# A language-model block on eight cores: folded embedding projection, own order per engine, casting transfers

## The chip, the cores and the metric

The kernel runs on the 8 cores of one Trainium2 chip. Each core takes one sequence of 256 tokens with all the weights, and the cores exchange nothing. The metric is the device time of the slowest core in microseconds (us). A core has four engines that compute, each with an instruction stream of its own: TensorE (PE), VectorE (DVE), ScalarE (ACT) and GpSimd (POOL); SyncE (SP) issues transfers. They wait for each other by semaphores only. PE's clock has two levels, 1.2 and 2.4 GHz; the profile's "granted clock" is its mean share of the higher one.

## What is computed

```python
h = (emb[x] @ W + b) * sqrt(512)             # x: (8, 256) token numbers, emb: (12500, 75)
n = layernorm(h)
q, k, v = n @ Wq.T, n @ Wk.T, n @ Wv.T       # 16 heads; q1, q2, k1, k2 of 16, v of 32
p1, p2 = softmax(q1 @ k1.T / 4), softmax(q2 @ k2.T / 4)
attn = p1 @ v - lam * (p2 @ v)               # lam from four vectors of 16
attn = attn * rsqrt(mean(attn**2) + 1e-5) * subln * (1 - lam_init)
h = h + attn @ Wo.T
xq = quant(layernorm(h))                     # to 255 levels per token, scaled back
x1, x3 = split(xq @ w13.T)                   # 1408 each
inner = rmsnorm(relu(x1)**2 * x3) * norm_w
h = h + quant(inner) @ w2.T
```

All of it is in float32.

## The kernel before

A core's 256 tokens are two tiles of 128. 16 heads and 2 tiles make 32 units of work in the attention, two units a pair, 16 pairs. The program is a list of jobs, each a kind and a number (`("S", 3)`), that `schedule()` writes out by hand and puts into `SCHEDULE` (L104). All engines walk the same list in the same order, and each does its own part of a job: with `MAX` DVE finds the maximum of a unit's scores, with `EXP` ACT takes the exponentials. A job that an engine has to wait for thus holds all that is behind it on that engine, and no engine's order can differ from the others'.

- **Front.** SP asks for the token numbers, W and b; POOL gathers the vectors of the embedding (L356). After both gathers SP asks for wq, wk and wv, 1 MB each, and behind them for eight small transfers: four vectors for lam and four copies of subln. PE warms up (L684, 18 multiplications of the identity), turns the gathered vectors (VT, L689) and multiplies by W (EM, L694). ACT copies h, DVE takes its statistics and normalises it (LN, L517 to L527), PE turns it (XT, L698).
- **q and k.** QK multiplies 4 chunks of wq and wk by x_t, 64 fp32 instructions (L705). ACT and DVE split the results into a rounded part and the rest (L424, L426, L531, L534). SP writes these parts to a scratch in DRAM (`store_parts`) and reads them back in another arrangement (`load_q`, `load_k`), three parts stacked over 96 partitions, so that one fp32r matmul gives the scores of a head.
- **Attention.** Per pair: two S (L722), two MAX (L548), four EXP (ACT L439), the reciprocal of the sums RS (DVE L553), the ratio RT (L557), two MIX that put p1 and -lam p2 together (L564), four turns DT (PE L728), their copy (ACT L444), and eight instructions of AV (L741). Three pairs of probabilities have room at a time (`SLOTS` is 6). V (L712) runs between the first pairs. A half tile later come the norm (L571 to L586 on DVE, a pow on POOL, L364), turns (L750) and the output projection WO (L756).
- **Weights of the FFN.** w13 comes in six pieces and w2 in four. Each is split into a high part in fp32r, by casts on ACT and DVE (jobs FS and F2, L498, L641, L503, L646), and a low part, by subtraction on POOL (FL and F3, L384, L389). PE multiplies by both.
- **FFN.** L1 to L3 normalise and quantise (L589 to L603), U1 and U3 multiply by the two halves of w13 (L774, L775), G1 to GA do the gate, I1 and I2 the norm and quantisation, IT turns, DN multiplies by w2 (L790, L791), Y adds to h (L649), and SP stores.

Of the kernel before, what the change touches and what calls it, by code (L numbers as in the profile page):

```python
# [15 lines left out]
T, D, E = 256, 512, 75  # L16
H, HD = 16, 16
# [8 lines left out]
SR = 3 * VD  # L26
# [10 lines left out]
WARM_UPS = [9, 10, 3]  # L37
KEEP_UPS = 4
BUSY_PAIRS = (0, 7, 8, 10, 13, 14, 15)
SLOTS = 6  # L40
IQ_HALVES = [(0, 6), (6, KF)]
W2_PIECES = [(0, 3), (3, 6), (6, 9), (9, KF)]

VAR, RSTD, AMAX, SCALE, INV, MS, RMS, AMAX2, SCALE2, INV2 = range(10)

def schedule():
    jobs = [("WU", 0), ("VT", 0), ("EM", 0), ("EM", 1), ("WU", 1), ("LN", 0), ("LN", 1), ("XT", 0), ("XT", 1)]
    jobs += [("QK", 0), ("LM", 0), ("QK", 1), ("FS", 0), ("FS", 1), ("QK", 2), ("FS", 2), ("FS", 3), ("QK", 3), ("LM", 1)]
    jobs += [("FL", n) for n in range(4)]

    middle = {  # L60
        7: [("N1", (0, 0))], 8: [("N2", (0, 0))], 9: [("N3", (0, 0))], 10: [("AC", (0, 0))],
        11: [("NS", (0, 1)), ("N2", (0, 1))], 12: [("N3", (0, 1))], 13: [("AC", (0, 1))],
    }
    end = {
# [5 lines left out]
    }  # L70
    jobs += [("S", 0)]
    for t in range(PAIRS + 3):
        units = [u for u in (2 * t, 2 * t + 1) if u < UNITS]
        mixed = 1 <= t <= PAIRS
        jobs += [("S", u + 1) for u in units if u + 1 < UNITS]
        if units:
            jobs += [("MAX", units[0])]
        if mixed:
            jobs += [("RS", t - 1)]
        if units:  # L80
            jobs += [("MAX", units[1])]
        jobs += middle.get(t, [])
        if mixed:
            jobs += [("RT", t - 1), ("MIX", t - 1)]
        jobs += [("EXP", u) for u in units]
        if 2 <= t < PAIRS + 2:
            jobs += [("DT", t - 2)]
# [13 lines left out]
    return jobs  # L101
# [718 lines left out]
```

## Time and profile before

| | |
|---|---|
| runs | 168.61, 168.77, 170.73 us; median 168.77 |
| profiled execution | span 168.7 us on core 7, the slowest; the others 163.9 to 167.5 |
| PE, DVE, ACT, POOL busy | 133.6, 114.8, 76.5, 61.5 us |
| granted clock, core 7 | 0.818 in the mean |
| transfers | 13878 packets, 19.73 MB |
| first exponential | starts at 44.81 us |
| last probabilities mixed | 107.4 us |
| first FFN matmul on the chain | 128.29 us |
| last matmul, then Y | 165.44 us |

The page's times are of one execution on one core. A busy engine is not always the one that sets the end; that is what the chain of waits shows: it goes back from the last instruction to what released it, and so on to the start. A duration in the chain is the part of an instruction, or of several in a row (x8), that the chain passes through.

### The profile page before, as it was taken

The numbers are of one execution on the slowest core, as the hardware profiler recorded it, in microseconds if no ns is written. First come the engines' busy times: TensorE is split into PE (matmuls) and PEld (weight loads), VectorE is DVE, ScalarE is ACT, GpSimd is POOL, SyncE is SP. The second block draws the span as 40 slices with busy tenths as digits, with TensorE's granted clock in tenths as the row PEclk, the third lists the DMA queues.
The fourth block names the chain that finished last, engine by engine and source line by source line (L and its number), as shares of the span: only waits on it lengthen the run. The fifth ranks groups of instructions, "written<-read, shape, count | busy, mean of one in ns | idle before, by whom it ended". The sixth has DMA issues, their size and how long they took to land.

```text
span 168.7 us, 1931 instructions; the slowest of 8 cores (163.9 to 168.7 us)
## 1 busy us (share of the span) xinstructions
PE 133.6 (79%) x592; PEld 101.5 (60%) x592; DVE 114.8 (68%) x209; ACT 76.5 (45%) x213; POOL 61.5 (36%) x43
## 2 busy tenths in 40 slices
PE   6697899208399999796699997909959969959892
PEld 6475688105045588574566966907526858848680
DVE  4971122299852999999984999995635956997301
ACT  3022112310353999694393957604051455582500
POOL 4311000399300000579256430581921976431000
PEclk9959999975957999965555898555678999996999
DMA  2189979399766999899920000000000000000011
GB/s 37 27 232 205 340 227 354 153 199 269 172 147 135 252 310 293 196 273 231 393 92 0 6 0 0 0 0 0 0 0 4 0 0 2 0 0 0 0 66 62
DMA packets 13878, 19.73 MB, mean 117 GB/s; under 512 B 2064, under 2 KB 7312, under 8 KB 13868
## 3 DMA queue, kind: packets, MB, share of 16 engines
q1 hardware_dynamic: 13708, 19.33, 40.9%
q0 software_dynamic: 160, 0.27, 0.8%
q8 instruction: 5, 0.08, 0.2%
q14 instruction: 5, 0.04, 0.1%
HBM read 16.98 MB, written 2.62 MB: 116 GB/s over the span
## 4 chain that ended last, share of the span: by engine, by line
DVE 34%; PE 33%; DMA 15%; ACT 5%; issue 5%; POOL 5%; SPq 0%; DVEq 0%; ACTq 0%
DMA wqkv<-wk_t 7%; DMA qk_parts<-qk_parts_sb 6%; DVE probs L564 6%; DVE neg_max L548 5%; DVE neg_lam L544 5%; DVE attn L586 5%; PE bank L712 5%; PE bank L756 4%; PE bank L741 4%; PE bank L790 4%; DVE ratio L557 3%; PE bank L791 3%; POOL rms L364 2%; PE bank L722 2%; PE bank L728 2%
## 5 line engine op out<-in xcount | busy, mean ns | idle before, releaser
L439 ACT ACTIVATE probs<-bank,neg_max 128x256 f32<-128x256 f32 x64 | 29.6, 480 | 23.5 <-DVE neg_max L548 23.2
L384 POOL TENSOR_TENSOR w_lo<-w_raw,w_hi 128x1024 fp32r<-128x1024 f32 (+1 forms) x12 | 26.0, 2185 | 31.6 <-ACT w_hi L498 31.6
L722 PE MATMUL bank<-k_stack,q_stack 96*128 96x512 f32 x32 | 17.8, 622 | 11.8 <-DMA k_stack<-qk_parts 7.8
L548 DVE TENSOR_REDUCE neg_max<-bank 128x2 f32<-128x512 f32 x32 | 21.5, 681 | 8.1 <-PE bank L722 8.1
L741 PEld LDWEIGHTS bank<-v,d_t 128*128 128x128 f32 x128 | 20.9, 246 | 0.2 <-issue 0.2
L741 PE MATMUL bank<-v,d_t 128*128 128x32 f32 x128 | 20.5, 311 | 0.0
L774 PE MATMUL bank<-w_lo,q_t 128*128 128x512 f32 (+1 forms) x48 | 19.9, 414 | 0.0
L775 PE MATMUL bank<-w_hi,q_t 128*128 128x512 f32 (+1 forms) x48 | 18.3, 381 | 0.0
L722 PEld LDWEIGHTS bank<-k_stack,q_stack 96*128 96x128 f32 x32 | 7.1, 237 | 18.6 <-issue 10.4
L564 DVE SCALAR_TENSOR_TENSOR probs<-probs,ratio 128x256 f32<-128x256 f32 x32 | 17.6, 592 | 0.6
L728 PE MATMUL bank<-ident,probs 128*128 128x128 f32 x64 | 13.0, 336 | 5.0 <-DVE probs L564 3.9
L705 PE MATMUL bank<-x_t,wqkv 128*128 128x256 f32 x64 | 14.3, 382 | 1.3 <-ACT x_t L418 0.7
L728 PEld LDWEIGHTS bank<-ident,probs 128*128 128x128 f32 x64 | 9.0, 168 | 9.5 <-issue 4.6
L705 PEld LDWEIGHTS bank<-x_t,wqkv 128*128 128x128 f32 x64 | 12.0, 190 | 3.5 <-DMA wqkv<-wk_t 1.0
L756 PE MATMUL bank<-wo,a_t 128*128 128x512 f32 x16 | 13.3, 966 | 0.6 <-ACT a_t L455 0.6
L439 ACT ACTIVATION_READ_ACCUMULATOR probs<-bank,neg_max 128x1 f32 x64 | 13.6, 212 | 0.0
L389 POOL TENSOR_TENSOR w_lo<-w_raw,w_hi 128x1536 fp32r<-128x1536 f32 (+1 forms) x4 | 12.8, 3190 | 1.0 <-DVE w_hi L646 1.0
L712 PE MATMUL bank<-wqkv,x_t 128*128 128x512 f32 x16 | 11.4, 871 | 0.0
L774 PEld LDWEIGHTS bank<-w_lo,q_t 128*128 128x128 f32 x48 | 9.6, 199 | 2.5 <-issue 1.0
L364 POOL TENSOR_TENSOR rms<-ssq,minus_half 128x8 f32<-128x8 f32 x4 | 7.4, 1852 | 8.9 <-DVE ssq L580 8.9
L775 PEld LDWEIGHTS bank<-w_hi,q_t 128*128 128x128 f32 x48 | 9.3, 194 | 2.2 <-issue 0.8
L444 ACT ACTIVATE d_t<-bank 128x512 f32<-128x512 f32 x16 | 9.8, 611 | 1.4 <-PE bank L728 1.4
(122 smaller groups left out, 222.0 us busy)
## 6 DMA issues: line engine op xcount, KB each, us to landing
w_raw<-w_t SPq DMA_DIRECT2D x4, 1024.0 KB, 11.0
w_raw<-w_t SPq DMA_DIRECT2D x5, 768.0 KB, 13.3
qk_parts<-qk_parts_sb SPq DMA_DIRECT2D x4, 512.0 KB, 6.3
k_stack<-qk_parts SPq DMA_DIRECT2D x24, 64.0 KB, 2.8
q_stack<-qk_parts SPq DMA_DIRECT2D x21, 64.0 KB, 4.1
wqkv<-wq_t SPq DMA_DIRECT2D x1, 1024.0 KB, 7.6
wqkv<-wk_t SPq DMA_DIRECT2D x1, 1024.0 KB, 11.0
wqkv<-wv_t SPq DMA_DIRECT2D x1, 1024.0 KB, 13.5
```

Of the source, the lines that this page charges most:

```text
L384: pool.tensor_tensor(w13_part(w13_lo, n), w13_part(w13_raw, n), w13_part(w13_hi, n).bitcast(F32), ALU.subtract).then_inc(w13_lo_ok, 1)
L439: activation(probs[:, n % SLOTS, a, :], b[0][:, a * T:(a + 1) * T], ACT.Exp, bias=neg_max[:, n, a:a + 1], accum_out=sums[:, n, a:a + 1]).t ...
L548: vec.tensor_reduce(neg_max[:, n, :], b[0][:, :].rearrange("p (a t) -> p a t", a=2), AX.X, ALU.max, negate=True).then_inc(max_ok, 1)
L564: vec.scalar_tensor_tensor(out=p1, in0=p2, scalar=ratio[:, u:u + 1], in1=p1, op0=ALU.mult, op1=ALU.add).then_inc(mixed_ok, 1)
L705: last = matmul(b[a][:, 0:T], wqkv[:, a, k, n * P:(n + 1) * P], x_t[:, k, :], start=(k == 0), stop=(k == KD - 1))
L712: last = matmul(b[0][:, :], x_t[:, k, i * P:(i + 1) * P], wqkv[:, 2, k, :], start=(k == 0), stop=(k == KD - 1))
L722: matmul(b[0][:, :], q_stack[0:SR, hd, :], k_stack[0:SR, hd, :], start=True, stop=True).then_inc(scored, 1)
L728: last = transpose(b[0][:, (s * TT + j) * P:(s * TT + j + 1) * P], probs[:, u % SLOTS, 0, j * P:(j + 1) * P], ident[:, :])
L741: last = matmul(b[0][:, to:to + VD], d_t[:, n % 2, s, j, :], v[:, j, hd * VD:(hd + 1) * VD], start=(j == 0), stop=(j == TT - 1))
L756: last = matmul(b[0][:, :], a_t[:, k, :], wo[:, k, :], start=(k == 0), stop=(k == KD - 1))
L774: matmul(b[0][:, 0:w], q_t_of[i][:, k, :], w13_lo[:, k, cols], start=(k == 0), stop=False)
L775: last = matmul(b[0][:, 0:w], q_t_of[i][:, k, :], w13_hi[:, k, cols], start=False, stop=(k == KD - 1))
```

## The change

Each engine gets a list of its own (`PE_ORDER`, `ACT_ORDER`, `DVE_ORDER`, `POOL_ORDER`), written out as a table; `schedule()` stays but no longer sets the order. The jobs become finer: WO and U1, U3 in parts of one or two blocks, DN in five, IT, I2 and the low parts row by row.

- **Folding.** DVE centres W and b over their 512 columns (EC), PE turns them (ET), and GW multiplies the result, emb_ct, by the halves of wq, wk and wv: g, 76 by 512 for each. QK and V then multiply g by the scaled embedding vectors (VS), with a contraction of 76. The normalised h and its turns are gone. The variance is taken by bn_stats from the product's PSUM bank. wq, wk and wv come in halves, and the first half of wq is asked for ahead of the wait for the gathers. The eight small transfers move from SP's queue to ACT's.
- **Scores.** q and k stay in SBUF. k is multiplied by two masks into `k_split`, and each head is one fp32 matmul over its 32 partitions; S, MAX, RS, RT and MIX go pair by pair, and the scores of two pairs have room. RS becomes a pow on POOL. The stores to DRAM, the stacking and the memset of k_stack are gone.
- **AV and norm.** AV writes 32 output partitions for each of four heads, for two pairs at a time; squares are summed by a matmul (SQ), the factor is spread by a matmul with a broadcast weight (RB), and DVE multiplies once (AT).
- **Weights.** The high parts of w13 and w2 come by transfers that cast, out of POOL's queue (HI, HI2), which read the weights a second time; the casts on ACT and DVE are gone. POOL subtracts row by row (LO, LO2), in its order between the RS.
- **Quantised values** stay in fp32 with a rounding constant, and are turned in fp32; ACT scales, DVE clips.
- **Warm-ups and fills.** 20 bf16 multiplications of 256 columns stand in one place, and 19 of 512 columns (`FILL`) between other jobs.

```diff
-WARM_UPS = [9, 10, 3]
-KEEP_UPS = 4
-BUSY_PAIRS = (0, 7, 8, 10, 13, 14, 15)
...
+WARM_UPS = 20
...
+FILL = {('AV', 0): 2, ('DT', 2): 2, ('SQ', 1): 1, ('U3', (1, 2, 0)): 1, ('DT', 3): 1, ('S', 9): 1, ('U3', (0, 0, 0)): 1, ('SQ', 3): 4, ('S', 11): 1, ('AV', 4): 2, ('DT', 4): 1, ('SQ', 0): 1, ('S', 10): 1}
...
+            def load_half(m, src, half):
+                cols = slice(half * HALF, (half + 1) * HALF)
+                sp.dma_start(wqkv[:, m, :, cols], src.rearrange("(k p) e -> p k e", p=P)[:, :, cols]).then_inc(w_in[m][half], 16)
+
+            load_half(0, wq_t, 0)
...
+            load_half(1, wk_t, 0)
+            load_half(0, wq_t, 1)
+            load_half(1, wk_t, 1)
+            for half in range(2):
+                load_half(2, wv_t, half)
+            sp.dma_start(wo[:, :, :], wo_t.rearrange("(k p) e -> p k e", p=P)).then_inc(wo_in, 16)
+            for n in range(2 * NC):
+                sp.dma_start(w13_piece(w13, n), w13_piece(w13_t.rearrange("(k p) f -> p k f", p=P), n)).then_inc(w13_in[n], 16)
...
+            sp.wait_ge(g_done, 6)
+            for n, (k0, k1) in enumerate(W2_PIECES):
+                sp.dma_start(w2[:, k0:k1, :], w2_t.rearrange("(k p) d -> p k d", p=P)[:, k0:k1, :]).then_inc(w2_in[n], 16)
...
+                    pool.tensor_tensor(ratio[:, us], sums[:, us, 1], minus_one[:, :], ALU.pow).then_inc(rs_ok, 1)
+                elif kind == "LO":
+                    m, k = n
+                    pool.wait_ge(w13_in[m], 16)
+                    pool.wait_ge(hi_in[m], 16)
+                    raw, high, low = (w13_piece(w, m)[:, k, :] for w in (w13, w13_hi, w13_lo))
+                    pool.tensor_tensor(low, raw, high.bitcast(F32), ALU.subtract).then_inc(lo_ok, 1)
...
+                elif kind == "HI":
+                    pool.wait_ge(w_in[2][1], 16)
+                    pool.dma_start(w13_piece(w13_hi, n), w13_piece(w13_t.rearrange("(k p) f -> p k f", p=P), n)).then_inc(hi_in[n], 16)
...
-                elif kind == "FL":
-                    pool.wait_ge(w13_hi_ok[n % 2], n // 2 + 1)
-                    pool.tensor_tensor(w13_part(w13_lo, n), w13_part(w13_raw, n), w13_part(w13_hi, n).bitcast(F32),
-                                       ALU.subtract).then_inc(w13_lo_ok, 1)
...
+                    step(vec.bn_stats(stats_e[:, :], emb_w[:, :]))
+                    step(vec.bn_aggr(mv_e[:, :], stats_e[:, :]))
+                    vec.tensor_scalar(emb_c[:, :], emb_w[:, :], mv_e[:, 0:1], None, ALU.subtract).then_inc(emb_c_ok, 1)
...
-                    vec.reciprocal(ratio[:, us], sums[:, us, 1]).then_inc(rs_ok, 1)
+                    vec.tensor_reduce(neg_max[:, 2 * n:2 * n + 2, :].rearrange("p u a -> p (u a)"), scores[n % 2][:, :].rearrange("p (a t) -> p a t", a=4),
+                                      AX.X, ALU.max, negate=True).then_inc(max_ok, 1)
...
+                for _ in range(FILL.get((kind, n), 0)):
+                    matmul(b[0][:, :], wq_high[:, 0:P], wq_high, start=True, stop=True)
...
+                    m, half, part = n
+                    pe.wait_ge(emb_ct_ok, 1)
+                    pe.wait_ge(w_in[m][half], 16)
+                    for k in HALF_BLOCKS[part]:
+                        last = matmul(b[0][0:E1, 0:HALF], emb_ct[:, k, :], wqkv[:, m, k, half * HALF:(half + 1) * HALF], start=(k == 0), stop=(k == KD - 1))
...
+                    vs_all = vs_t[:, :, :].rearrange("p i t -> p (i t)")
+                    matmul(b[1][:, 0:T], g[:, 1, n * P:(n + 1) * P], vs_all, start=True, stop=True).then_inc(k_done, 1)
+                    matmul(b[0][:, 0:T], g[:, 0, n * P:(n + 1) * P], vs_all, start=True, stop=True).then_inc(q_done, 1)
...
+                    i, m = divmod(n, HH)
+                    c = 2 * m // HC
+                    pe.wait_ge(q_all_ok, c + 1)
+                    pe.wait_ge(k_split_ok, 2 * (c + 1))
+                    for s in range(2):
+                        rows = slice((2 * m + s) % HC * VD, ((2 * m + s) % HC + 1) * VD)
+                        last = matmul(b[s][:, :], q_all[rows, c, i * P:(i + 1) * P], k_split[rows, c, :, :].rearrange("p a t -> p (a t)"),
+                                      start=True, stop=True)
...
-                    matmul(b[0][:, :], q_stack[0:SR, hd, :], k_stack[0:SR, hd, :], start=True, stop=True).then_inc(scored, 1)
...
+                    for j in range(TT):
+                        for r in range(HC):
+                            hd, rows = HC * c + r, slice(r * VD, (r + 1) * VD)
+                            last = matmul(b[0][rows, c % 2 * P:(c % 2 + 1) * P], v[:, j, hd * VD:(hd + 1) * VD], d_t[:, (2 * n + r // 2) % 4, r % 2, j, :],
                                           start=(j == 0), stop=(j == TT - 1))
...
+                    for k in range(chunks):
+                        for r in range(HC):
+                            hd = (c0 + k) * HC + r
+                            last = matmul(b[0][r * VD:(r + 1) * VD, k * P:(k + 1) * P], rms[:, i, hd:hd + 1].to_broadcast([P, VD]), ident[:, :],
+                                          start=True, stop=True)
```

On PE, ahead of the attention, before: warm-ups (L684), the turns of the gathered vectors (L689), the embedding product (L694), more warm-ups, the turns of the normalised h (L698), the projection (L705) and the first S. An fp32 product is one row here and two instructions in the trace; a turn is one in both.

```order
L684 MATMUL bank<-ident 128x128 x9
L689 MATMUL bank<-ident,vecs 75x128 x2
L694 MATMUL bank<-emb_w,vec_t 128x512 x2
L684 MATMUL bank<-ident 128x128 x10
L698 MATMUL bank<-ident,x 128x128 x8
L705 MATMUL bank<-x_t,wqkv 128x256 x32
L722 MATMUL bank<-k_stack,q_stack 128x512 x3
```

On PE in the same place now:

```order
L657 MATMUL bank<-ident,emb_c 128x76 x4
L653 MATMUL scores<-ident 128x256 x20
L662 MATMUL bank<-ident,vecs 76x128 x2
L673 MATMUL scores<-weights,emb_ct 76x256 x2
L667 MATMUL bank<-emb_w,vec_t 128x512
L673 MATMUL scores<-weights,emb_ct 76x256 x2
L667 MATMUL bank<-emb_w,vec_t 128x512
L673 MATMUL scores<-weights,emb_ct 76x256 x4
L673 MATMUL bank<-weights,emb_ct 76x256 x2
L679 MATMUL bank<-ident,vs 76x128 x2
L673 MATMUL bank<-weights,emb_ct 76x256 x2
L685 MATMUL scores<-vs_t,g 128x256
```

The warm-ups (L653) now stand behind the turns of the centred embedding matrix (L657) and ahead of those of the gathered vectors (L662). The 64 instructions of the projection have become GW parts of two jobs (L673), laid between the embedding product (L667) and the first QK (L685, L686), and 12 more follow behind the first two S (L697).

On POOL, from the cast of the identity and the pows (L364) to the low parts (L384), before:

```order
L359 CAST ident_b<-ident 128x128
L364 TENSOR_TENSOR rstd<-var_eps,minus_half 128x1 x2
L381 DMA q_stack<-qk_parts 32x4x128 x3
L384 TENSOR_TENSOR w13_lo<-w13_raw,w13_hi 128x2x512 x5
L364 TENSOR_TENSOR rms<-ssq,minus_half 128x8
L384 TENSOR_TENSOR w13_lo<-w13_raw,w13_hi 128x2x512 x3
```

On POOL now, where `w13_hi<-w13_t` are the casting transfers, `ratio<-sums` the pows of RS and `w13_lo` the low parts:

```order
L313 TENSOR_TENSOR rstd<-var_eps,minus_half 128x1 x2
L344 DMA w13_hi<-w13_t 128x4x512
L330 TENSOR_TENSOR ratio<-sums,minus_one 128x2
L344 DMA w13_hi<-w13_t 128x4x512 x2
L330 TENSOR_TENSOR ratio<-sums,minus_one 128x2
L344 DMA w13_hi<-w13_t 128x4x512
L344 DMA w13_hi<-w13_t 128x4x384 x2
L330 TENSOR_TENSOR ratio<-sums,minus_one 128x2
L326 TENSOR_SCALAR k_split<-k_all,half_mask 128x256 x4
L330 TENSOR_TENSOR ratio<-sums,minus_one 128x2
L336 TENSOR_TENSOR w13_lo<-w13,w13_hi 128x512 x3
```

The issues of the six casting transfers stand between the first three RS, and behind the fourth RS the low parts of w13 begin; before, POOL had no part in a pair.

Towards the end of the attention on POOL now:

```order
L330 TENSOR_TENSOR ratio<-sums,minus_one 128x2
L336 TENSOR_TENSOR w13_lo<-w13,w13_hi 128x512
L336 TENSOR_TENSOR w13_lo<-w13,w13_hi 128x384
L330 TENSOR_TENSOR ratio<-sums,minus_one 128x2
L352 DMA w2_hi_a<-w2_t 128x3x512
L330 TENSOR_TENSOR ratio<-sums,minus_one 128x2
L336 TENSOR_TENSOR w13_lo<-w13,w13_hi 128x384
```

The first row of the fifth piece's low part (128x384) stands ahead of the last two RS, and the first casting transfer of w2 between them.

## Rows read from the trace of the kernel before

**Rows 1.** the table of cores: span, mean granted clock of TensorE.

```profile
core 7: 168.7 us, clock 0.818
```

**Rows 2.** table by stage: busy PE, PEld, DVE, ACT, POOL, PEclk, DMA share, GB/s.

```profile
54.00:82.00 28.00, 23.06 (x136) 18.27 (x135) 27.12 (x53) 21.23 (x73) 11.17 (x5) 0.84 0.97 267
...
104.00:124.00 20.00, 14.37 (x55) 11.17 (x54) 15.57 (x26) 5.33 (x10) 11.45 (x5) 0.57 0.00 0
```

**Rows 3.** the chain of waits up to the attention: start us, us, what.

```profile
0.74 1.76 DMA idx<-ids
...
4.29 2.40 DMA vecs<-emb,idx
...
7.23 11.02 DMA wqkv<-wk_t
18.30 2.01 PE bank L705 x8
...
21.20 10.87 DMA qk_parts<-qk_parts_sb
...
34.81 9.07 DVE neg_lam L544
...
44.81 1.94 ACT probs L439 x8
```

**Rows 4.** the chain of waits in the attention.

```profile
54.16 0.44 PE bank L728 x4
54.59 1.73 PE bank L712 x4
...
62.45 0.88 DVE probs L564 x2
63.34 0.60 DVE neg_max L548
...
64.76 0.88 DVE probs L564 x2
...
79.15 2.54 DVE probs L564
...
106.48 0.88 DVE probs L564 x2
```

**Rows 5.** instructions by line on POOL: busy us, mean ns, idle before.

```profile
L384 POOL TENSOR_TENSOR w_lo<-w_raw,w_hi 128x1024 fp32r<-128x1024 f32 (+1 forms) x12 | 26.0, 2185 | 31.6 <-ACT w_hi L498 31.6
...
L364 POOL TENSOR_TENSOR rms<-ssq,minus_half 128x8 f32<-128x8 f32 x4 | 7.4, 1852 | 8.9 <-DVE ssq L580 8.9
...
L381 POOL DMA_DIRECT2D q_stack<-qk_parts x3 | 2.2, 744 | 18.7 <-DMA qk_parts<-qk_parts_sb 18.7
...
L364 POOL TENSOR_TENSOR rstd<-var_eps,minus_half 128x1 f32<-128x1 f32 x2 | 1.1, 569 | 6.9 <-DVE var_eps L525 6.9
```

**Rows 6.** instructions by line on PE, from 0 to 7 us.

```profile
L684 PE MATMUL bank<-ident 128*128 128x128 f32 x18 | 3.9, 409 | 1.5 <-POOL ident L352 1.5
```

**Rows 7.** the chain of waits after the attention.

```profile
124.78 3.52 PE bank L756 x4
128.29 0.23 PE bank L774
...
165.44 0.75 DVE h L649
```

**Rows 8.** DMA queues, and an issue with its median us to landing.

```profile
q1 hardware_dynamic: 13708, 19.33, 40.9%
q0 software_dynamic: 160, 0.27, 0.8%
...
lam_in<-lq SPq DMA_DIRECT2D x2, 8.0 KB, 10.3
```

**Rows 9.** instructions by line on DVE.

```profile
L564 DVE SCALAR_TENSOR_TENSOR probs<-probs,ratio 128x256 f32<-128x256 f32 x32 | 17.6, 592 | 0.6
...
L557 DVE SCALAR_TENSOR_TENSOR ratio<-sums,neg_lam,ratio 128x2 f32<-128x2 f32 x16 | 7.7, 484 | 0.0
```

More of the change, by code:

```diff
@@ L76, in schedule @@
         if units:
-            jobs += [("MAX", units[0])]
+            jobs += [("MAX", t)]
         if mixed:
-            jobs += [("RS", t - 1)]
-        if units:
-            jobs += [("MAX", units[1])]
+            jobs += [("RS", t - 1), ("RT", t - 1), ("MIX", t - 1)]
+        jobs += [("EXP", u) for u in units]
         jobs += middle.get(t, [])
         if mixed:
[L84 to L87, printed above, removed]
@@ L156, in __call__ @@
         self.eng.wait_ge(self.sem, self.done)
-def overlay(nc, first, then):
-    def size(tensors):
-        return sum(int(np.prod(shape[1:])) * mybir.dt.size(dt) for _, shape, dt in tensors)
-    with ExitStack() as held:
-        early = [held.enter_context(nc.sbuf_tensor(*x)) for x in first]
-    rest = size(first) - size(then)
-    if rest > 0:
-        then = then + [(f"after_{then[-1][0]}", [P, rest // mybir.dt.size(F32)], F32)]
-    return early, [nc.sbuf_tensor(*x) for x in then]
 def build(nc, ids, emb, tok_w, tok_b, wq_t, wk_t, wv_t, wo_t, lams, subln, w13_t, w2_t, norm_w, out):
-    scratch = nc.dram_tensor("qk_parts", (NCH, P, 4, T), F32, kind="Internal").ap()
     with ExitStack() as ctx:
@@ L209, in build, with shared @@
-        xn_of = [relu[:, :], slot[:, 2 * 2 * T:3 * 2 * T]]
-        q_t_of = [q_t[:, :, :], q_t_1[:, :, :]]
-        relu_of = [relu[:, :], slot[:, T * 2:2 * 2 * T]]
-        gated_of = [gated_0[:, :], slot[:, 3 * 2 * T:3 * 2 * T + F]]
-        wo = sb("wo", [P, KD, D])
-        h = sb("h", [P, TT, D])
-        v = sb("v", [P, TT, D])
+        def shared(first, then):
+            with ExitStack() as held:
+                early = [held.enter_context(nc.sbuf_tensor(name, shape, F32)) for name, shape in first]
+            size = lambda x: int(np.prod(x[1][1:])) * mybir.dt.size(x[2] if len(x) > 2 else F32)
+            rest = sum(map(size, first)) - sum(map(size, then))
+            late = [sb(*x) for x in then]
+            if rest > 0:
+                sb(f"after_{then[-1][0]}", [P, rest // 4])
+            return early + late
@@ L296, in load_q @@
-            def load_q(i, c):
-                for r, part in enumerate((0, 0, 2)):
-                    sp.dma_start(q_rows(r, c), parts_of(c)[part][:, :, i * P:(i + 1) * P]).then_inc(stacked[i][c], 16)
-            def load_k(c):
-                for r, part in enumerate((1, 3, 1)):
-                    for a in range(2):
-                        rows = slice(r * VD + a * HD, r * VD + (a + 1) * HD)
-                        sp.dma_start(k_stack[rows, c * HC:(c + 1) * HC, a * T:(a + 1) * T].bitcast(F32),
-                                     parts_of(c)[part, a * HD:(a + 1) * HD]).then_inc(stacked[0][c], 16)
@@ L442, in _ @@
                     act.wait_ge(d_turned, n + 1)
[L443 to L456 removed]
+                    need(act, av_done, n // 2 - 1)
@@ L664, in freed, with split @@
                         "DN": lambda: (y_ok, n[0] + 1)}[kind]()
+            def split(pieces, jobs, by_pool, by_dve):
+                of_dve = sum(1 for job in jobs[:pieces] if on_dve(*job))
+                need(pe, by_pool, pieces - of_dve)
+                need(pe, by_dve, of_dve)
             holder = {}
-            for kind, n in SCHEDULE:
-                if kind not in PE_KINDS and kind != "WU":
-                    continue
+            for kind, n in PE_ORDER:
                 b = [bank[k] for k in banks_of(kind, n)]
-                for k in banks_of(kind, n):
+                stage = {"SQ": "NORM", "RB": "NORM"}.get(kind, kind)
+                for a, k in enumerate(banks_of(kind, n)):
@@ L792, in _ @@
-                    if half == 1:
+                    i, part = n
+                    pe.wait_ge(iq_t_ok, len(PARTS) * i + part // 2 + 1)
+                    for k in range(*DN_PARTS[part]):
+                        split(k + 1, [("LO2", k) for k in range(KF)], lo2_ok, lo2_dve_ok)
+                        matmul(b[0][:, :], iq_t[:, i, k, :], w2_lo[:, k, :], start=(k == 0), stop=False)
+                        last = matmul(b[0][:, :], iq_t[:, i, k, :], w2_hi(k, k + 1)[:, 0, :], start=False, stop=(k == KF - 1))
@@ L793, in _ @@
+                    if part == len(DN_PARTS) - 1:
                         last.then_inc(down_done, 1)
```

716 lines of the change are left out of this document (353 added, 363 removed), and 27 rows, old and new, of tables (FIXED_BANKS, end, mixed).

## The prediction

> **What bounds the kernel now.** I first read the table of cores: the profiled core 7 is the slowest and its span is 168.7 us [rows 1]; as the median of the runs shown is 168.77 us, span and time are taken as one. Then the table by stage: between 54 and 82 us DVE is busy 27.12 of 28 us, and between 104 and 124 us no engine is full while PE's clock is 0.57 in the mean [rows 2]. Then the chain of waits, in three parts. Ahead of the attention it is a row of transfers: the gather lands at 6.7 us, wk 11 us later, eight 256-column matmuls take 2.01 us, the q and k parts go to DRAM (10.87 us) and come back stacked, and DVE spends 9.07 us on a subtraction of one element; the first exponential starts at 44.81 us [rows 3]. In the attention the chain walks from DVE row to DVE row, 2.31 us from one pair's mix (62.45) to the next (64.76), except where a single mix takes 2.54 us; the last mix ends at 107.4 [rows 4]. The long DVE rows lie beside POOL's subtractions for the low parts of w13 (L384, 2.2 us each [rows 5]). From the last mix to the end it is 61 us: norm, output projection, FFN.
>
> **The front.** The change removes the projection of 64 matmuls, four stores, 48 stacking transfers and the k_stack memset; q, k and v come from g, the embedding matrix times W. The first exponential then hangs on a chain that I price link by link. The embedding matrix is asked for behind the token numbers, which took 1.76 us from 0.74 on [rows 3], and is in at about 3.6; three DVE rows and four turns have it centred and turned by 6. The 20 warm-ups stand in PE's order ahead of the gather's transposes. No row of before shows a bf16 one; 18 fp32 rows of 128 columns took 3.9 us [rows 6], and per column fp32 takes twice what fp32r takes (0.44 for four of 128 [rows 4], 0.23 for one of 512 [rows 7]); if bf16 goes like fp32r, 256 columns cost the same 0.22, and 20 of them 4.3. They end at 10.3, or at 8.2 if they run at the high clock; I take 10.3, as the 18 ran low. The gather's vectors thus wait 3.5 us longer than their landing asks. Then the turn, 1.0, two EM of 0.86 (L712, 1.73 for two jobs [rows 4]) and the two GW parts in between, 1.0 each (eight rows of 256 columns took 2.01 [rows 3], a part has four): 15.0. Statistics, POOL's pow of 0.57 [rows 5], scaling, turning, copying: 3.5. QK 0 and 1 with their evictions 1.8, S(0) 1.7: 22. One MAX over 1024, two of 0.60 [rows 4]: 23. The weight halves needed here, 1.6 MB behind the gather, are in by 13 at the 280 GB/s that q1 shows (19.33 MB in 40.9% of the span [rows 8]). **First exponential at 23 against 44.81.** Bounds: 20 (warm-ups at the high clock, S jobs at once) to 27: the eight small transfers move to ACT's queue, and DVE's LM, which waits for them, stands ahead of LN; the row nearest is 10.3 us to landing [rows 8], behind 3 MB of weights where now 0.5 MB lies ahead.
>
> **The pairs.** DVE per pair: MAX 1.2, ratio 0.21, two mixes 0.88 [rows 4]: 2.29; the reciprocal becomes a pow on POOL. ACT keeps eight rows of exponentials (1.94 [rows 3]) and one copy, which held the 2.31 pace before. Sixteen pairs are 36.6. DVE's other work up to the last mix (copies of v and k, three norm multiplies, h and its statistics for tile 0) is about 18 rows of 0.4 to 0.7: 9. The casts of w13 and w2 leave DVE and ACT. Then the stretching beside POOL: L564 takes 592 ns in the mean against 440 undisturbed, x32, L557 484 against 210, x16 [rows 9]; together that was 9 us lost while POOL was busy 20 us in the stages from 54 to 104, the first of which has 11.17 [rows 2]. By POOL's order now 17 rows of low parts, each half of 2.185 us [rows 5], and 16 pows of 0.57 stand ahead of the last mix: 28 us, so 9 x 28/20 = 12. The sum is 57: **last mix at 80 against 107.4.** Bounds: 68 without stretching, 88 with every subtraction holding a mix for its whole length (17 x 1.1 = 19).
>
> The Trainium skill speaks against this part: SBUF — State Buffer, section "Who interferes with whom", says that a DVE instruction with two SBUF inputs contends with a GpSimd instruction that reads SBUF. The mix of 2.54 us agrees. By the rule alone each subtraction may hold a mix, which is the upper bound above and a rival below; the means of before came to half of it, and I go by them.
>
> PE under the pairs: S becomes two fp32 jobs of K = 32. Its price lies between 1.73 us, two full fp32 jobs in turn, and 0.87 if the two, in different rows of the array, run at once [rows 4]. An AV (two pairs) is eight jobs on 32 output partitions, two 0.107 us instructions each [rows 4]: 1.71 in turn, half if at once. With the turns (0.44) a pair is 1.8 to 3.0 us, under DVE's 3.5 with everything in it, but GW, V, QK, RB and WO come on top; no row of before shows two parts of the array at work at once. I take 1.3 for S, the middle, and 0.96 for AV. From S(0) to the end PE then has S 21, the rest of GW, V and QK 8.5, turns 7, AV 7.7, RB and SQ 4.2, WO 6.8, fills 4, QT 0.9, U 20.5, IT 2.4, DN 10: 93 at the full clock; all in turn, 109.
>
> **The weights.** High parts come by casting transfers from POOL's queue, 5.8 MB for w13 and 2.9 for w2. Six issues stand around the first three pows. An issue of 128 rows costs 0.744 us [rows 5]; these have 512, so six cost 4.5 to 18 us, and the third mix comes 0 to 7 us late. I take 0, because the three pairs of probs slots let MAX and EXP run on, and keep 7 for the range. For casting there is no row: q0, with the gathers in it, moved 0.27 MB in 0.8% of the span, 200 GB/s, q1 280 [rows 8]. The pieces wanted ahead of the last two pows, 14.5 MB with all that goes before, land at 57 to 77; the pows are due at about 72.
>
> **The tail.** After the last mix PE has, at the full clock: turns, QT and AV 1.8; U1 and U3, 64 rows of 0.23 and 32 three quarters as wide: 20.5; WO of tile 1, four fp32 jobs of 0.86: 3.4; RB and SQ 2; IT and the second QT, 26 turns: 2.9; DN, 44 of U's kind [rows 7]: 10. Sum 40.6. Not covered: 1 us between the last AV and its multiply (a chain of 4 us against 3.5 of work; POOL's pow was 1.85 in the mean [rows 5]), 1 ahead of the second DN, and Y with the store, 3.3 (165.44 to 168.7 [rows 7]): 46. At the low clock rows double: four of WO took 3.52 at 124.78 [rows 7] against 1.73 for such four [rows 4]; half of such a stretch is expected here, 1. **80 + 46 + 1 = 127 us.** The low parts of w2 on POOL lie beside U.
>
> **Rivals.**
> - *Tiles in turn.* If the K = 32 jobs do not run at once, PE is full from 22 on: 22 + 109 + 2 + 3.3 + 2 of low clock = 138. Speaking for it: every row shown follows its neighbour on PE. The Trainium skill, TensorEngine Tiling (Array Packing), "Key Properties", has tiles of one mode run in parallel but says that a change of mode drains TensorE; no run here shows either.
> - *Low clock.* The core's mean was 0.818 [rows 1], and 0.57 while the norm chain kept PE waiting [rows 2]. If the 93 us of PE go at 0.818: 22 + 114 + 2 + 3.3 = 141.
> - *POOL late.* At 200 GB/s for all weights, or 18 us of issues, pow waits for a subtraction, that for a transfer, DVE for the pow: plus 7 to 9, 135.
> - *Full stretching.* Every subtraction holds a mix: plus 8, 135.
> - *No stretching*, since POOL's rows are half as long: 115.
> - *Slower than before.* The last two pows stand in POOL's order behind the first row of the fifth low part. If that piece's casting transfer lands after 122 us, the last mix ends after 123 and 46 follow: 169. That takes 5 MB between 18 and 122 us, under 48 GB/s, a quarter of q0's 200; slower by over 2% from 46 GB/s down.
> - *It does not do what it says*: a small transfer holds LM and with it the front; plus 4, inside the range.
>
> **How the numbers follow.** My case 0.42 (127; 119 to 133 by its own bounds), tiles in turn 0.15, low clock 0.14, POOL late 0.13, full stretching 0.06, no stretching 0.07, slower 0.03. The range goes from 112 (no stretching and the early front) to 146 (tiles in turn, part of the low clock); tiles in turn with the whole of it (22 + 133 + 5.3 = 160), and the slower one are left out. A measurement of this kernel tells about 2% from no change, 165.4 to 172.1: faster 0.95, same 0.02, slower 0.03.
>
> **What would show it.** First exponential between 20 and 27. The two S jobs of a pair together, or one behind the other. Mixes over 0.44 only beside POOL's subtractions. No pow waiting behind a transfer between 30 and 70. Last mix at 75 to 86, then rows of 0.23 in U and DN. It is wrong if the first exponential is past 30, if DVE stands idle for POOL between 40 and 80, or if the clock from 85 on is under 0.8.

## The result, and the profile after

The changed kernel takes 142.21 us (median of four runs, 141.88 to 142.41) against 169.12 us of the kernel before (168.61 to 170.73): a ratio of 0.837, with an interval from 0.828 to 0.847. 27 us are gone, where 42 were forecast. In some executions a core or a die runs slower than in the others; the ratios and the times below leave those out.

The profiled execution took 142.02 us. In the table of cores its slowest, core 2, stands beside one with a shorter span (compare [rows 1]):

```profile
core 0: 132.6 us, clock 0.923
...
core 2: 140.2 us, clock 0.878
```

All profiles of after below are of core 2. First parts of the chain of waits up to the last mix, columns start us, duration us, what (compare [rows 3] and [rows 4]):

```profile
0.74 2.77 DMA idx<-ids
...
5.97 4.33 DMA vecs<-emb,idx
...
10.82 7.61 DMA weights<-wq_t
18.57 1.06 PE bank L673 x4
...
22.44 1.20 PE scores L697 x8
23.64 5.33 PE bank L673 x24
28.97 1.06 PE scores L697 x4
...
39.34 3.99 POOL w_lo L336 x3
43.33 0.84 POOL ratio L330
...
44.46 1.90 DVE probs L519 x2
...
49.56 2.07 PE scores L697 x4
...
54.20 2.01 PE scores L697 x4
56.20 1.05 PE bank L705 x4
57.25 0.43 PE scores L649
57.68 2.01 PE scores L697 x4
...
63.16 1.01 PE bank L730 x16
64.18 1.71 PE bank L714 x32
...
81.18 2.01 PE bank L737 x2
...
84.04 3.03 PE bank L737 x4
...
91.31 0.88 DVE probs L519 x2
```

The parts of q and k no longer go to DRAM, and the subtraction of 9 us is gone. The gathered vectors land at 10.30 instead of 6.7, and a GW part then waits for half of wq until 18.57. The last mix ends at 92.19.

In the attention the chain is the thing to read. Before it stepped from DVE row to DVE row, 2.31 us a pair [rows 4]. Now two parts have to be told apart. Between 35 and 49.56 us it goes through DVE, POOL and ACT: the fifth pow (43.33) stands behind three subtractions, DVE's ratio and mixes (1.90 for two) behind the pow, and PE behind all of them. From 49.56 it stays on PE until 89.06, but for 2 us at 66.6: from one S (54.20) to the next (57.68) it is 3.48 us, made up of two score jobs (2.01), four turns (1.05) and a fill (0.43), with no wait between. A pair of score jobs takes 2.01 there and 1.06 at 28.97: the same four instructions at the two clock levels, 1.2 and 2.4 GHz. The table by stage (from:to, length, then busy PE, PEld, DVE, ACT, POOL, and PEclk, DMA share, GB/s) shows where each level holds; its last three rows are the stretch by which the runs below are compared, all the pairs, and the tail:

```profile
24.80:49.00 24.20, 20.40 (x114) 9.92 (x112) 18.69 (x28) 16.39 (x64) 20.10 (x22) 1.00 1.06 298
49.00:66.10 17.10, 16.54 (x86) 8.05 (x87) 10.38 (x20) 10.30 (x40) 12.49 (x12) 0.50 1.08 294
66.10:69.50 3.40, 2.33 (x12) 0.86 (x10) 1.75 (x3) 2.83 (x11) 3.39 (x4) 1.00 1.05 282
69.50:86.60 17.10, 17.10 (x71) 8.23 (x69) 11.11 (x22) 9.89 (x37) 8.52 (x9) 0.50 0.60 192
...
54.00:82.00 28.00, 26.93 (x143) 12.67 (x143) 17.77 (x30) 17.85 (x66) 19.50 (x19) 0.56 0.85 247
...
24.80:92.20 67.40, 61.04 (x341) 29.92 (x339) 44.84 (x81) 41.95 (x154) 48.52 (x50) 0.75 0.86 245
92.20:140.20 48.00, 42.44 (x224) 32.27 (x224) 22.01 (x60) 23.45 (x48) 29.91 (x29) 1.00 0.19 55
```

For 34.2 us of the attention PE runs at half clock. It is not idle there: 16.54 of 17.10 us busy in the first stretch, 17.10 of 17.10 in the second. Ahead of the first fall PE had idled 2.71 us at a stretch, until 49.56; ahead of the second, 1.07 of 3.40 us, until 68.71. It rose at 66.1, behind RB and AV (L730, L714), and at 86.6, within WO (L737): both times behind work without a score job in it. The Trainium skill, "TensorE: Matmul & The Clock Gate", "Part 1: The HAM clock gate", ties the clock to how busy TensorE has been; by the busy column alone the second stretch would stand at the high level, the row says 0.50, and the measurement decides. What went with the low level is the question of the experiments.

Four lines of the page, by line and engine (busy us, mean ns of one, idle before):

```profile
L336 POOL TENSOR_TENSOR w_lo<-w,w_hi 128x512 fp32r<-128x512 f32 (+1 forms) x24 | 28.8, 1216 | 0.0
...
L508 DVE TENSOR_REDUCE neg_max<-scores 128x4 f32<-128x1024 f32 x16 | 19.4, 1220 | 13.8 <-PE scores L697 13.8
...
L519 DVE SCALAR_TENSOR_TENSOR probs<-probs,ratio 128x256 f32<-128x256 f32 x32 | 19.9, 662 | 0.4
...
L344 POOL DMA_DIRECT2D w_hi<-w_t x6 | 4.6, 778 | 7.2 <-DMA weights<-wv_t 7.2
```

DVE's MAX waits 13.8 us for PE's scores; the subtractions (L336) never wait, for a transfer or anything else; a mix takes 662 ns against 592 [rows 9]; an issue of a casting transfer takes 0.78 us.

### The profile page after: what moved, and what is told of

It reads as the page before. It is cut to its first block, busy times and chain, and to the rows that moved or that the text cites. A ratio compares the mean times of both kernels' runs of the same rounds, so it can differ in the third digit from the quotient of the medians.

```text
span 140.2 us, 2061 instructions; the slowest of 8 cores (132.6 to 140.2 us)
## 1 busy us (share of the span) xinstructions
PE 120.3 (86%) x641; PEld 73.0 (52%) x641; DVE 75.1 (54%) x166; ACT 70.7 (50%) x213; POOL 82.9 (59%) x88
## 4 chain that ended last, share of the span: by engine, by line
PE 65%; DMA 10%; DVE 10%; POOL 6%; issue 3%; ACT 3%; SPq 0%; ACTq 0%; DVEq 0%; POOLq 0%
PE scores L697 12%; PE bank L737 7%; PE bank L705 6%; DMA weights<-wq_t 5%; PE bank L673 5%; PE scores L753 4%; PE scores L754 4%; PE bank L769 3%; PE bank L770 3%; PE bank L754 3%; PE bank L753 3%; DMA vecs<-emb,idx 3%; POOL w_lo L336 3%; PE bank L714 3%; DVE probs L519 2%
## 5 line engine op out<-in xcount | busy, mean ns | idle before, releaser
L401 ACT ACTIVATE probs<-scores,neg_max 128x256 f32<-128x256 f32 x64 | 29.4, 480 | 14.6 <-DVE neg_max L508 8.5
L336 POOL TENSOR_TENSOR w_lo<-w,w_hi 128x512 fp32r<-128x512 f32 (+1 forms) x24 | 28.8, 1216 | 0.0
L697 PE MATMUL scores<-k_split,q_all 32*128 32x512 f32 x64 | 23.0, 829 | 5.0 <-ACT probs L401 4.6
L508 DVE TENSOR_REDUCE neg_max<-scores 128x4 f32<-128x1024 f32 x16 | 19.4, 1220 | 13.8 <-PE scores L697 13.8
L330 POOL TENSOR_TENSOR ratio<-sums,minus_one 128x2 f32<-128x2 f32 x16 | 11.6, 726 | 16.1 <-ACT probs L401 16.1
L519 DVE SCALAR_TENSOR_TENSOR probs<-probs,ratio 128x256 f32<-128x256 f32 x32 | 19.9, 662 | 0.4
L705 PEld LDWEIGHTS bank<-ident,probs 128*128 128x128 f32 x64 | 9.7, 182 | 10.5 <-issue 7.7
L705 PE MATMUL bank<-ident,probs 128*128 128x128 f32 x64 | 13.9, 349 | 0.8 <-ACT d_t L406 0.7
L401 ACT ACTIVATION_READ_ACCUMULATOR probs<-scores,neg_max 128x1 f32 x64 | 13.6, 213 | 0.0
L697 PEld LDWEIGHTS scores<-k_split,q_all 32*128 32x128 f32 x64 | 6.0, 229 | 10.7 <-ACT probs L401 6.5
L753 PE MATMUL scores<-w_lo,q_t 128*128 128x512 f32 (+1 forms) x28 | 11.2, 399 | 0.0
L737 PE MATMUL bank<-wo,a_t 128*128 128x512 f32 x16 | 10.4, 774 | 0.0
L754 PE MATMUL scores<-w_hi,q_t 128*128 128x512 f32 (+1 forms) x28 | 10.4, 370 | 0.0
L673 PE MATMUL bank<-weights,emb_ct 128*76 128x256 f32 x32 | 7.5, 382 | 0.7 <-DMA weights<-wq_t 0.7
L754 PE MATMUL bank<-w_hi,q_t 128*128 128x512 f32 (+1 forms) x20 | 7.7, 384 | 0.0
L753 PE MATMUL bank<-w_lo,q_t 128*128 128x512 f32 (+1 forms) x20 | 7.7, 383 | 0.0
```

The costliest lines, as they stand in the source:

```text
L330: pool.tensor_tensor(ratio[:, us], sums[:, us, 1], minus_one[:, :], ALU.pow).then_inc(rs_ok, 1)
L336: pool.tensor_tensor(low, raw, high.bitcast(F32), ALU.subtract).then_inc(lo_ok, 1)
L401: activation(probs[:, n % SLOTS, a, :], b[0][:, a * T:(a + 1) * T], ACT.Exp, bias=neg_max[:, n, a:a + 1], accum_out=sums[:, n, a:a + 1]).t ...
L508: vec.tensor_reduce(neg_max[:, 2 * n:2 * n + 2, :].rearrange("p u a -> p (u a)"), scores[n % 2][:, :].rearrange("p (a t) -> p a t", a=4), ...
L519: vec.scalar_tensor_tensor(out=p1, in0=p2, scalar=ratio[:, u:u + 1], in1=p1, op0=ALU.mult, op1=ALU.add).then_inc(mixed_ok, 1)
L673: last = matmul(b[0][0:E1, 0:HALF], emb_ct[:, k, :], wqkv[:, m, k, half * HALF:(half + 1) * HALF], start=(k == 0), stop=(k == KD - 1))
```

## The experiments

Theory at the start: after a pause of PE the clock falls, and the attention, now paced by PE, pays. Rivals: the fills cost more than they give; POOL's work holds DVE and so PE; the shape of the score jobs themselves, 32 rows of the array, goes with the low clock.

**The fills left out.**

```diff
-FILL = {('AV', 0): 2, ('DT', 2): 2, ('SQ', 1): 1, ('U3', (1, 2, 0)): 1, ('DT', 3): 1, ('S', 9): 1, ('U3', (0, 0, 0)): 1, ('SQ', 3): 4, ('S', 11): 1, ('AV', 4): 2, ('DT', 4): 1, ('SQ', 0): 1, ('S', 10): 1}
+FILL = {}
```

> The 19 fills are left out, nothing else. Theory L (what the change lost against the sum is the low clock between 49 and 87 us, where PE sets the pace at half speed): the fills in that stretch are 0.43 us each, about 9 of them, so without them 138 to 140 us if they are ballast; if they hold the clock up, the low stretches grow beyond the 34 us of the slowest core and the time is 144 or more. Theory P (POOL's in-order pow and its stretching of the mixes set the pace, the clock only goes with it): 142, no change, since PE's fills wait for nothing.

141.48 us, ratio 0.834 (0.826 to 0.843), no different from the change, as Theory P had it. The clocks of the cores in the profiled execution were 0.850 to 0.887 against 0.878 to 0.924. The 19 fills bought some clock and cost as much as it gave.

**The reciprocal back on DVE**, ahead of the ratio, and the pow taken from POOL.

```diff
-                    us = slice(2 * n, 2 * n + 2)
-                    pool.tensor_tensor(ratio[:, us], sums[:, us, 1], minus_one[:, :], ALU.pow).then_inc(rs_ok, 1)
...
+                    vec.reciprocal(ratio[:, us], sums[:, us, 1]).then_inc(rs_ok, 1)
```

> RS goes back from POOL (pow, 0.73 us, behind subtractions of 1.2) to DVE (reciprocal, 0.155 us), just ahead of RT; all else as it is. Theory L: PE's lull of 2.7 us at 47 to 49.5 us came from the fifth pow waiting behind three subtractions; without it the low stretch starts later or is at least 10 us shorter, the time goes to 133 to 137. Theory P: the time falls by the pow's waits alone, 16 x 0.5 = 8 us at the most, 134 to 138, with the low stretches as long as now (20 to 34 us by core). Against both: DVE's order was made with RS elsewhere and the reciprocal now waits for EXP on DVE itself with a MAX behind it; then 142 or more.

149.71 us, ratio 0.881 (0.872 to 0.890): slower, the third of the cases expected. DVE's wait for POOL's pow is gone and the clocks are lower (0.834 to 0.915), so that wait alone is not what lowers the clock. The edit did not remove PE's pause, though: on the slowest core PE still stood idle for 2.43 us, until 51.21. The page's line of its mixes:

```profile
L517 DVE SCALAR_TENSOR_TENSOR probs<-probs,ratio 128x256 f32<-128x256 f32 x32 | 24.6, 808 | 0.4
```

A mix became 146 ns longer than in after: POOL's subtractions, no longer spaced by pows, lie beside more of them. That this is the reason was not tested apart.

**The 17 subtractions of the attention moved behind the last pow.** Only `POOL_ORDER` differs.

```diff
+POOL_ORDER = [x for x in POOL_ORDER[:POOL_ORDER.index(("RS", 15)) + 1] if x[0] != "LO"] + [x for x in POOL_ORDER if x[0] == "LO" and x[1] < (4, 1)] + POOL_ORDER[POOL_ORDER.index(("RS", 15)) + 1:]
```

> The 17 subtractions that stand ahead of the last two pows in POOL's order are moved behind the last pow; nothing is left out. Theory L: no lull at 47, low clock under 10 us in the pairs, last mix at 78 to 82 instead of 92. Theory P: mixes 0.44 us instead of 0.66, last mix 7 to 9 us earlier, at 84, and the clock as low as now. In both, the first FFN parts then wait for low parts at 1.2 us a row, 22 us of them, so the end is 138 to 146.

152.70 us (one run), slower, and above the range that both theories gave. The page's line of the mixes, then the table by stage (of the execution of 152.61):

```profile
L520 DVE SCALAR_TENSOR_TENSOR probs<-probs,ratio 128x256 f32<-128x256 f32 x32 | 16.0, 542 | 0.4
```

```profile
54.00:82.00 28.00, 24.43 (x164) 12.38 (x164) 17.34 (x37) 17.27 (x60) 11.94 (x13) 0.75 0.86 245
82.00:104.00 22.00, 3.20 (x36) 1.88 (x37) 3.17 (x7) 1.67 (x4) 21.97 (x20) 0.50 0.04 9
```

Without subtractions beside them mixes take 542 ns, and the last mix ends at 83.9 us instead of 92.2. PE's longest pause in the pairs is 1.07 us, until 59.69, and the clock falls only behind it, at 61.1. Then PE stands still, 3.20 of 22 us, until POOL (21.97 of 22) has made the low parts. The subtractions beside the attention cost something and cannot simply be put off.

**Scores over all 128 rows.** Each score job reads the whole chunk, so that it sums over four heads.

```diff
-                        rows = slice((2 * m + s) % HC * VD, ((2 * m + s) % HC + 1) * VD)
+                        rows = slice(0, P)
```

> Each score matmul contracts over all 128 partitions of its chunk instead of 32 (so a head's scores are replaced by the sum over the four heads of the chunk); two jobs in turn, 1.73 us a pair at the full clock against 1.06 now. If the low clock comes from PE's lull alone: it stays low as long as now, S is 3.4 us a pair in it, and with some 9 pairs there the time is 150 to 156. If what stays low is due to score jobs that use a quarter of the rows each: the low stretches shrink to under 15 us and the time is 134 to 141 in spite of the longer jobs.

133.97 to 135.26 us, ratio 0.796 (0.788 to 0.803), 5% under the change, though each pair's score jobs take longer. From its chain (first two pairs, one pair), and the table by stage:

```profile
22.06 3.51 PE scores L697 x8
...
30.75 1.73 PE scores L697 x4
```

```profile
54.00:82.00 28.00, 26.04 (x181) 13.81 (x179) 21.23 (x44) 21.32 (x79) 24.23 (x25) 1.00 0.81 227
```

A pair costs 1.73 us instead of 1.06, and PE stays at 2.4 GHz on every core of the profiled execution (0.996 to 1.000). Here 16 x 0.67 = 11 us of work were added to the engine that paces, and the kernel got nearly 8 us faster.

**32 rows, but both heads of a pair on the same ones**, so that they go in turn.

```diff
-                        rows = slice((2 * m + s) % HC * VD, ((2 * m + s) % HC + 1) * VD)
+                        rows = slice((2 * m) % HC * VD, ((2 * m) % HC + 1) * VD)
```

> Both score jobs of a pair read the same 32 rows (so the second head's scores are replaced by the first's); they cannot run at once, as with 128 rows, but light a quarter of the rows. Theory A (the clock goes with the share of the array that PE's work uses): low clock for 20 us or more on every core, S 1.73 us a pair at the full and 3.4 at the low clock, 147 to 156 us. Theory B (the clock goes with PE's gaps in time, and the longer jobs of the 128-row run closed them): clock 1.0 as there, 133 to 137 us.

161.42 us (one run; the profiled execution took 165.60): above the 147 to 156 that Theory A gave, and far above B's 133 to 137. The chain and the stage show the last experiment's counterpart:

```profile
55.64 3.71 PE scores L697 x4
```

```profile
54.00:82.00 28.00, 27.66 (x66) 11.68 (x66) 10.31 (x19) 12.36 (x46) 14.55 (x15) 0.50 0.86 245
```

Jobs in turn, as with 128 rows, PE busier than there (27.66 against 26.04 of 28), and the clock is 0.50 instead of 1.00. What differs is the rows that a score job reads. A pause of PE is not needed for the fall: on this core PE stood idle for at most 0.34 us at a stretch between 24 and 90 us, and the clock fell at 38.7 and rose at 86.5. With 128 rows PE had waits of up to 0.69 us in its pairs and the clock held.

**Four fills after each turn**, the jobs of 32 rows kept: 56 fills in place of 4.

```diff
+FILL.update({("DT", n): 4 for n in range(1, 15)})
```

> Scores as in the change; four fills of 512 bf16 columns (0.22 us each at the full clock) ahead of the turns of pairs 1 to 14, 56 in place of the 5 there. By A and by B this holds the clock: low stretches under 10 us, 132 to 137 us. If the fills do not hold it, they are 0.43 us each on PE, which sets the pace then: some 10 pairs x 1.6 us, 152 or more.

134.34 us (133.75 to 135.53), ratio 0.794 (0.783 to 0.804), 5.5% under the change; no later run is clearly below it. Cores and stage:

```profile
core 7: 132.0 us, clock 0.987
```

```profile
54.00:82.00 28.00, 26.62 (x197) 13.18 (x196) 20.96 (x37) 18.68 (x68) 21.88 (x22) 0.94 0.93 262
```

Over the 28 us PE is no busier than in after (26.62, there 26.93), but gets through 197 instructions instead of 143; without the fills, 164 instead of 137. The clock fell once, behind a pause of 1.07 us until 62.90. Four fills take 0.92 to 1.08 us in the chain, so the 52 more are 12 to 14 us of matmuls whose result nobody uses.

**Two fills after each turn** place the cost between.

```diff
+FILL.update({("DT", n): 2 for n in range(1, 15)})
```

> As the run with four fills ahead of each turn, but two: 28 instead of 56. Both theories: if two hold the clock, PE's chain in the pairs is up to 14 x 0.43 = 6 us shorter and DVE or ACT sets the pace, 129 to 133 us. If two are too few, low stretches of 10 to 20 us come back on some cores and the time is 135 to 140.

138.47 us (one run), ratio 0.814 (0.809 to 0.820): two are too few. The profiled execution, of 136.98, has core clocks of 0.924 to 0.984. The stage:

```profile
54.00:82.00 28.00, 26.58 (x167) 12.68 (x172) 19.50 (x34) 18.91 (x73) 19.42 (x19) 0.78 0.82 237
```

**128 rows in a way that computes all of the reference.** ACT writes q four times for each chunk, each time scaled by a mask that leaves one head.

```diff
+                    for r in range(HC):
+                        last = activation(q_all[:, n, r, :], b[0][:, 0:T], ACT.Copy, scale=head_mask[:, r:r + 1])
...
+                        r = (2 * m + s) % HC
+                        last = matmul(b[s][:, :], q_all[:, c, r, i * P:(i + 1) * P], k_split[:, c, :, :].rearrange("p a t -> p (a t)"),
```

> The 128-row scores made right: ACT evicts q four times per chunk, each time scaled by the mask of one head, so that the other heads' rows are zero, and the score job contracts over all 128 rows. Theory A and B both: clock 1.0 as in the run with 128 rows, S 1.73 us a pair; ACT has 12 more copies of 0.38 us, 1.1 of them ahead of the first S and the rest under DVE; 135 to 138 us. If zeros in the rows count for less, the low clock comes back: 145 to 152.

135.96 us, ratio 0.800 (0.791 to 0.809), clocks 0.995 to 1.000: as with the summed scores, and 1.5 us behind them, with more work on ACT.

**64 rows.** The same with two masks, for the even and the odd head of a pair.

```diff
+                    for r in range(2):
+                        last = activation(q_all[:, n, r, :], b[0][:, 0:T], ACT.Copy, scale=pair_mask[:, r:r + 1])
...
+                        rows = slice(2 * m % HC * VD, (2 * m % HC + 2) * VD)
```

> Halfway: q evicted twice per chunk, with a mask for the even and one for the odd heads; the score jobs contract over the pair's 64 rows and run in turn. Theory A: low clock between that of the change (20 to 34 us) and none, 136 to 148 us. Theory B: clock 1.0, 134 to 137 us, as with 128 rows in turn.

136.59 us, ratio 0.803 (0.793 to 0.812); the stage, of an execution of 138.22:

```profile
54.00:82.00 28.00, 27.26 (x168) 13.51 (x167) 20.68 (x42) 21.37 (x79) 23.92 (x24) 1.00 0.86 245
```

So 64 rows keep the high clock as 128 do, and 32 do not, whether together or in turn. Neither theory holds as it was stated: B failed with the 32 rows in turn, and A, by which the clock goes with the share of the array, asked here for some low clock in the pairs, and there is none. Why the step lies between 32 and 64 rows, no run shows.

**The small transfers back on SP's queue**, behind wv, with ACT's and DVE's LM behind the first maxima and exponentials, on top of the four fills.

```diff
+            for n, lv in enumerate(lams):
+                sp.dma_start(lam_in[:, n, :], lv.partition_broadcast(P)).then_inc(lam_in_ok, 16)
...
-            for n, lv in enumerate(lams):
-                act.dma_start(lam_in[:, n, :], lv.partition_broadcast(P)).then_inc(lam_in_ok, 16)
```

> Four fills; the eight small transfers go back from ACT's queue to SP's, behind the halves of wv, and LM behind the second MAX. If they are what made the token numbers land at 3.5 instead of 2.5 us and the gathers at 10.0 instead of 6.7, the gathers land by 7.5, the embedding matrix is turned by 6.5 instead of 8.5, the warm-ups end at about 10.5 and the first exponential starts 1 to 2 us earlier; 132 to 133.5 us. If it was the first half of wq, which stays ahead of the gathers, nothing moves: 134.3. If they now land after 25 us, RT 0 waits for them: 135 or more.

133.41 and 133.47 us, at most 1 us under the four fills alone; three other runs, 137.04 to 140.80, each had a core with a mean clock of 0.938 to 0.950. The token numbers landed at 2.5 again on the profiled core, the second gather at 8.2 to 8.6 by core instead of 8.9 to 10.3 in after; before it was 6.7 to 6.9. About half of the delay of the gathers was due to the small transfers. From there the 20 warm-ups hold PE, the second row of the chain:

```profile
6.57 0.77 PE bank L658 x4
7.33 4.27 PE scores L654 x20
11.60 0.43 PE bank L663 x2
```

**No warm-ups**, with the four fills.

```diff
-WARM_UPS = 20
+WARM_UPS = 0
```

> Four fills; the 20 warm-ups are left out. If they only stand in the way (they end 0 to 2.6 us after the gathers have landed), the first exponential is 1 to 2 us earlier: 132 to 134. If they bring the clock up, it now rises later than 12 us, the GW and embedding rows are twice as long for some us, and the first exponential is 2 to 5 us later: 136 to 139.

134.0 to 135.4 us, ratio 0.786 (0.780 to 0.793), the same as with them. In the chain four GW instructions stand at the low clock:

```profile
10.85 1.71 PE scores L674 x4
```

With warm-ups, and the four fills too, such a row takes 0.86. The first exponential starts at 23.9 to 25.4 by core without them and at 21.9 to 24.6 with them, and the end does not move: neither of the two cases expected.

**All of it**: four fills, the small transfers on SP, 10 warm-ups, and the second half of the GW parts behind the first two S.

```diff
-WARM_UPS = 20
+WARM_UPS = 10
...
+FILL.update({("DT", n): 4 for n in range(1, 15)})
```

> The four fills and three edits of the front together: the eight small transfers on SP's queue behind wv, 10 warm-ups instead of 20, and the GW parts of the second halves behind the first two S instead of ahead of the first QK. Gathers land at 8.5 us as with the small transfers alone, the warm-ups then end at about 9.4 instead of 11.6, and the first S does not wait for the second halves (2 us of GW): first exponential 3 to 4 us earlier than with the fills alone, at 20 to 21; the pairs and the tail as there, PE's clock at 1.0: 130 to 132 us. If the clock comes up later with 10 warm-ups, or if PE in the pairs absorbs what the front gains, since the GW parts only move behind: 132.5 to 134.5.

134.39 us (one run); the other five, 138.49 to 142.93, had a core with a long stretch at the low clock. The first exponential started at 20.8 to 22.4 by core, some 2 us earlier than with four fills alone. The last pair of mixes did not come earlier: it began at 80.3 to 82.3 on the seven cores without the long stretch, and at 78.8 to 82.6 with four fills alone. The 130 to 132 us expected did not come. On core 1, the slowest of the profiled one, the chain shows why the small transfers are no safe gain:

```profile
18.74 9.19 DMA subln_col<-subln
```

Behind the weights one landed at 27.9, LM waited for it, the ratio behind LM too, PE stood idle until 31.09, and that core's clock stood at 0.50 from 31 to 51 us.

## Why the prediction was right and wrong

The direction held, and the time is 15 us above the point. The steps that differ sum to it: 1.8 around the span, 1.8 at the front, 10.4 in the pairs, 2.0 in the tail, less the 1 set apart for the low clock.

- **Span and time as one: wrong by 1.8.** [Rows 1] show 168.7 beside a median of 168.77, but the time lies above the longest span by 2.0 to 2.1 us in every execution of the kernel before whose spans are listed, so that profile must be of the execution of 170.73. In after 142.02 stands beside 140.2; over all runs 1.75 to 2.56 us lie outside the span.
- **First exponential at 23: 24.80.** The transfer step failed: the idx wait is 2.77 instead of 1.76, and the gathers and half of wq come later than forecast (10.3 and 18.6, against 6.7 and 13). The warm-ups, priced as the holder, were not it on this core: they were done at 11.6, and what stood behind them waited for wq. S(0) and S(1) at 1.20 gave part of it back.
- **The pairs, 57 us set by DVE: 67.4, set by PE.** This is the step that failed, and in two ways. DVE's sum was too high: it was busy 44.8 us in this stage, not 57. A mix lost 222 ns beside POOL (662 less the 440 of [rows 4]), 7 us for 32 where 12 were taken; and 440 is the step from row to row, a mix alone takes 480 ns, so that the 7 is too high by some 1.3 us, and what the prediction took as lost before likewise. The rest of its rows comes to 3.3 us (44.8 less 15 MAX of 1.22, 19.9 of mixes and 16 ratios of 0.21), where 9 were taken. And PE, forecast at 1.8 to 3.0 us a pair below DVE, paces with 3.48 at the low clock, from 49.56 on. The stages of the pairs with four fills, then with 128 rows:

```profile
24.10:83.50 59.40, 56.37 (x359) 27.90 (x358) 45.97 (x82) 41.95 (x153) 48.61 (x50) 0.97 0.97 273
```

```profile
25.10:84.20 59.10, 55.46 (x347) 30.25 (x345) 42.94 (x82) 42.19 (x154) 47.88 (x49) 1.00 0.94 268
```

At the high clock they took 59.4 and 59.1 us: near 57, but it is PE that is nearly full there (56.4 and 55.5 us busy), and not DVE (46.0 and 42.9).

- **Low clock, one stretch, 1 us: at least 8.** 67.4 less 59.4 or 59.1 is 8, and both of those versions carry 11 to 14 us of additional PE work that the change has not. By the mean clocks core 0 of after has 20.4 us at the low clock, core 2 has 34.2, and their pairs, from the first exponential to the last mix, take 61.5 and 67.4; of the 7.6 us between their spans 1.7 are the front. By that line, 5.9 us for 13.8, the whole would be some 15 us, an estimate, as no run had the high clock without more work on PE.
- **The rival "low clock", 141.** Its time is what came, and the low clock is what the runs showed, but its figure was partly luck: it took 0.818 for all of PE's work, where after has 0.878, with all of the low clock in the attention. Its reason, PE kept waiting, covers the two falls in after, and not that the clock stays low under a PE that is busy 17.10 of 17.10 us.
- **Tiles in turn: wrong, as forecast.** S(0) and S(1), eight instructions on four row strips, took 1.20 us; in turn they took 3.51 (with 128 rows), a factor of 2.9. The Trainium skill, "TensorE: Matmul & The Clock Gate", "Part 3: Packing small matmuls — row/col tiling", states 3.07 for four tiles of 32 rows; the trace agrees nearly. A pair alone took 1.06, where 1.3 was taken; sixteen instructions of AV took 0.57 at the high clock, where 0.96 was. So PE had less work than forecast, and more time.
- **POOL late: not by a transfer.** L336 never waited, and an issue of 512 rows cost 0.78, like one of 128 [rows 5], not four times that; taking 0 for the third mix was right. But POOL's order held DVE: its ratio waited 2.1 us in all for the pow between 40 and 80 us, which the prediction had named as a sign of being wrong, and the fifth pow behind three subtractions lies on the chain to PE's pause of 2.71 us.
- **Tail 46: 48.0.** PE was busy 42.4 us in it where the sum had 40.6, at the high clock throughout.
- **Slower than before, and not doing what it says: neither came.** The small transfers held the gathers, not LM (behind the weights, in the last run, they held LM on one core).

## What to carry to other kernels

When an engine is made to work on strips of its array, price the job at both clock levels and look in the stage afterwards which of them was granted: here score jobs of 0.6 of the time left the engine at half its clock for 34 of 67 us, and longer jobs over 64 or 128 rows, or matmuls without use between them, made the kernel 4 to 5.5% faster. And check with a pace in the chain which engine sets a loop: a sum for one engine that lands near the measured time is no evidence that this engine set it.

## What the runs showed that was not expected

- The busy share of PE does not order the clock: 27.66 of 28 us busy at 0.50 (32 rows in turn), 26.93 at 0.56 (after), 26.04 at 1.00 (128 rows), 27.26 at 1.00 (64 rows). Nor do PE's pauses by themselves: without one over 0.34 us the clock fell (32 rows in turn).
- Eight small transfers on another queue at the start moved the landing of the second gather from 8.2 to 8.6 us by core to 8.9 to 10.3, and that of the token numbers on the profiled core from 2.5 to 3.5.
- A row of the low parts took 1.22 us on POOL, more than the half of 2.185 [rows 5] that was taken.
- Starting the attention some 2 us earlier, or leaving out 20 warm-ups, moved the end by nothing that these runs could tell; the earlier start was gone by the last mix.
